# Raw-x distances with a mean-free context, and a three-part square root shared with GpSimd, in a cross-attention and mixture-of-experts kernel

## What was changed

x is no longer normalised ahead of the transposes: raw x is turned, and it is multiplied with a context from which each row's mean has been taken, so that the mean of x drops out. The reciprocal deviation of a row is applied to the product where the squared lengths are added; GpSimd prepares the sum of the two squared lengths (`aab`) for each row. Moments are taken in two halves of 16 rows in place of four quarters; ScalarE copies both halves of a turned tile. The square root's table operation is gone from the costs: the root is c times exp(-0.5 ln c), corrected once as before. The work is in three parts, items 0 to 15, 16 to 39 and 40 to 76, the first two corrected on VectorE and the third on GpSimd; ScalarE takes logarithm and exponential part by part. The context is loaded first on the queue of x, and the zeros of the skewed buffer are written once x has come.

```diff
@@ -16,7 +16,7 @@
 CH = S // QUAD
 W = CH + 1
 CUT = 16
-PARTS = (slice(0, CUT), slice(CUT, CTX))
+PARTS = ((0, CUT), (CUT, 40), (40, CTX))
...
@@ -130,6 +132,8 @@
     inv = place("inv", [P, CTX, W], at=[f_at])
     rest = place("rest", [P, CTX, W], at=[cst_at])
     zeros = place("zeros", [P, W * 16], at=[m_at])
+    ctx_mid = place("ctx_mid", [CTX, B, D], at=[m_at + 4096])
+    aab = place("aab", [P, CH, CTX], at=[(r_at + W * 4 + 31) // 32 * 32])
...
@@ -321,27 +325,29 @@
 
         @block.sync
         def _(sp):
+            sp.dma_start(ctx_sb[:, :, :], ctx.rearrange("b i d -> i b d")).then_inc(ctx_loaded, 16)
             for g in range(4):
                 sp.dma_start(xk[:, 8 * g:8 * g + 8, :], xk_dram[:, 8 * g:8 * g + 8, :]).then_inc(x_loaded[g], 16)
 
             sp.wait_ge(zeros_ready, 1)
+            sp.wait_ge(x_loaded[3], 16)
             for n in range(0, NT, 16):
...
-                sp.wait_ge(cost_ready, part + 1)
+            for part, (lo, hi) in enumerate(PARTS):
+                sp.wait_ge(cost_ready[part], 1)
                 for b in range(B):
                     dst = bass.AP(tensor=cost_skew.tensor, offset=(b * QUAD * NT + lo) * W,
                                   ap=[[(NT + 1) * W, QUAD], [1, (hi - lo) * W]])
                     sp.dma_start(dst, cost[QUAD * b:QUAD * b + QUAD, lo:hi, :].rearrange("p i w -> p (i w)")
                                  ).then_inc(cost_out, 16)
                 sp.wait_ge(cost_out, 16 * B * (part + 1))
-                if part == 1:
+                if hi == CTX:
                     hi = NT
                 sp.dma_start(cst[:, lo:hi, :].rearrange("p t w -> p (t w)"), cost_skew[:, lo * W:hi * W]
-                             ).then_inc(cost_in, 16)
+                             ).then_inc(cost_in[part], 16)
...
@@ -435,11 +442,29 @@
             pool.memset(fill[:, 0:D], 0.0).then_inc(fill_ready, 1)
             pool.iota(fill[:, D:ROW], [[1, 1]], base=DUMP, channel_multiplier=1,
                       allow_small_or_imprecise_dtypes=True).then_inc(fill_ready, 1)
-            for g in range(4):
-                pool.wait_ge(norm_ready, g + 1)
-                for k in range(8 * g + 5, 8 * g + 8):
-                    pool.tensor_scalar(xk[:, k, :], xk[:, k, :], sm[:, 0, k:k + 1], sm[:, 1, k:k + 1],
-                                       ALU.add, ALU.mult).then_inc(xn_pool, 1)
+            pool.wait_ge(row_ready, 1)
+            for h in range(2):
+                pool.wait_ge(norm_ready, h + 1)
+                for k in range(CH // 2 * h, CH // 2 * (h + 1)):
+                    ins = pool.tensor_scalar(aab[:, k, :], aa_row[:, :], sm[:, 9, k:k + 1], None, ALU.add)
+                    if k % 4 == 3:
+                        ins.then_inc(shifted_rows, 1)
+
+            lo, hi = PARTS[2]
+            c, r, d, i = (m[:, lo:hi, 1:W] for m in (cost, root, rest, inv))
+            pool.wait_ge(clipped, 3)
+            pool.wait_ge(inverted, 3)
+            pool.tensor_tensor(r, c, i, ALU.mult).then_inc(refine_step, 1)
+            pool.wait_ge(refine_step, 1)
+            pool.tensor_tensor(d, r, r, ALU.mult).then_inc(refine_step, 1)
+            pool.wait_ge(refine_step, 2)
+            pool.tensor_tensor(d, c, d, ALU.subtract).then_inc(refine_step, 1)
+            pool.wait_ge(refine_step, 3)
+            pool.tensor_tensor(d, d, i, ALU.mult).then_inc(refine_step, 1)
+            pool.wait_ge(refine_step, 4)
+            pool.tensor_scalar(d, d, 0.5, None, ALU.mult).then_inc(refine_step, 1)
+            pool.wait_ge(refine_step, 5)
...
@@ -483,45 +508,37 @@
 
         @block.scalar
         def _(act):
-            act.dma_start(ctx_sb[:, :, :], ctx.rearrange("b i d -> i b d")).then_inc(ctx_loaded, 16)
             act.dma_start(gw[:, :], gate_w).then_inc(weights_loaded, 16)
+            act.wait_ge(fill_ready, 1)
+            act.activation(warm[:, :], tiny[:, :], ACT.Sqrt)
             act.wait_ge(ctx_turned, 1)
             for c in range(KC):
                 act.activation(ctxT[:, c, :, :].rearrange("p b i -> p (b i)"), psC[c][:, 0:B * CTX],
                                ACT.Copy, scale=-2.0).then_inc(ctxT_ready, 1)
 
-            def std(g):
-                act.wait_ge(var_ready, g + 1)
-                act.activation(sm[:, 3, 8 * g:8 * g + 8], sm[:, 2, 8 * g:8 * g + 8], ACT.Sqrt).then_inc(std_ready, 1)
-
             def copy_turned(n):
                 act.wait_ge(turned, n + 1)
                 if n >= 2:
                     act.wait_ge(dist_ready, n - 1)
-                act.activation(xT[:, n % 2, 0, :, :], psT[n % 2][0][:, :, :], ACT.Copy).then_inc(xT_act, 1)
-
-            act.wait_ge(fill_ready, 3)
-
-            std(0)
-            for g in range(4):
-                if g < 3:
-                    std(g + 1)
-                act.wait_ge(norm_ready, g + 1)
-                for k in range(8 * g, 8 * g + 5):
-                    act.activation(xk[:, k, :], xk[:, k, :], ACT.Identity, scale=sm[:, 1, k:k + 1],
-                                   bias=sm[:, 4, k:k + 1]).then_inc(xn_act, 1)
-                copy_turned(2 * g)
-                copy_turned(2 * g + 1)
-
-            for part, rows in enumerate(PARTS):
+                for c in range(KC):
+                    ins = act.activation(xT[:, n % 2, c, :, :], psT[n % 2][c][:, :, :], ACT.Copy)
+                ins.then_inc(xT_act, 1)
+
+            def std(h):
+                s = slice(CH // 2 * h, CH // 2 * (h + 1))
+                act.wait_ge(var_ready, h + 1)
+                act.activation(sm[:, 3, s], sm[:, 2, s], ACT.Sqrt).then_inc(std_ready, 1)
+
+            for n in range(8):
+                copy_turned(n)
+                if n in (2, 6):
+                    std(n // 4)
+
+            for part, (lo, hi) in enumerate(PARTS):
                 act.wait_ge(clipped, part + 1)
-                act.activation(root[:, rows, 1:W], cost[:, rows, 1:W], ACT.Sqrt).then_inc(rooted, 1)
-            for rows in PARTS:
-                act.activation(inv[:, rows, 1:W], cost[:, rows, 1:W], ACT.Ln, bias=tiny[:, :]).then_inc(logged, 1)
-            for part, rows in enumerate(PARTS):
+                act.activation(inv[:, lo:hi, 1:W], cost[:, lo:hi, 1:W], ACT.Ln, bias=tiny[:, :]).then_inc(logged, 1)
                 act.wait_ge(logged, part + 1)
-                act.activation(inv[:, rows, 1:W], inv[:, rows, 1:W], ACT.Exp, scale=-0.5).then_inc(inverted, 1)
...
@@ -625,10 +642,10 @@
         @block.tensor
         def _(pe):
             pe.wait_ge(const_ready, 2)
-            pe.wait_ge(ctx_loaded, 16)
+            pe.wait_ge(centred, 1)
             for c in range(KC):
                 for b in range(B):
-                    mm = pe.transpose(psC[c][:, b * CTX:(b + 1) * CTX], ctx_sb[:, b, c * P:(c + 1) * P],
+                    mm = pe.transpose(psC[c][:, b * CTX:(b + 1) * CTX], ctx_mid[:, b, c * P:(c + 1) * P],
                                       ident[0:CTX, 0:CTX])
             mm.then_inc(ctx_turned, 1)
...
@@ -650,13 +667,10 @@
                               onesb[:, :].unsqueeze(1).to_broadcast([P, 4, P]), start=True, stop=True)
 
             def turn(n):
-                g, h = n // 2, n % 2
-                pe.wait_ge(xn_act, 5 * g + (4 if h == 0 else 5))
-                if h == 1:
-                    pe.wait_ge(xn_pool, 3 * g + 3)
+                h = n % 2
+                pe.wait_ge(x_loaded[n // 2], 16)
                 if n >= 2:
                     pe.wait_ge(xT_act, n - 1)
...
+            def moments(s, ready):
                 me, m2e, mo, m2o = (stats[:, s, i] for i in (1, 2, 4, 5))
                 dve.tensor_tensor(sm[:, 5, s], me, mo, ALU.subtract)
                 dve.tensor_tensor(sm[:, 6, s], m2e, m2o, ALU.add)
@@ -874,15 +885,18 @@
                                               op0=ALU.mult, op1=ALU.add))
                 dve.tensor_scalar(sm[:, 2, s], sm[:, 6, s], 1.0 / D, EPS, ALU.mult, ALU.add).then_inc(ready, 1)
 
-            def statistics(g):
-                dve.wait_ge(x_loaded[g], 16)
-                for k in range(8 * g, 8 * g + 8):
+            def half(h):
+                return slice(CH // 2 * h, CH // 2 * (h + 1))
+
+            def statistics(h):
+                for k in range(CH // 2 * h, CH // 2 * (h + 1)):
+                    if k % 8 == 0:
+                        dve.wait_ge(x_loaded[k // 8], 16)
                     ins = dve.bn_stats(stats[:, k, :], xk[:, k, :])
                 link(ins)
-                moments(g, var_ready)
-
-            def inverse_root(g):
-                s = slice(8 * g, 8 * g + 8)
+                moments(half(h), var_ready)
+
+            def inverse_root(s):
...
                 link(dve.tensor_scalar(t, t, -0.5, 1.5, ALU.mult, ALU.add))
                 link(dve.tensor_tensor(r, r, t, ALU.mult))
 
-            def norms(g):
-                s = slice(8 * g, 8 * g + 8)
+            def norms(h):
+                s = half(h)
                 r, t = sm[:, 1, s], sm[:, 8, s]
-                dve.wait_ge(std_ready, g + 1)
```

(140 more changed lines are left out.)

## The program it belongs to

```python
# x (4, 1024, 256), ctx_1024 (4, 77, 256), all float32
xn = (x - mean(x)) / sqrt(var(x) + 1e-5)                    # over the last axis
for b in range(4):                                          # small = ctx[b], large = xn[b]
    D = sqrt(max(|ctx_i|^2 + |xn_j|^2 - 2 ctx_i . xn_j, 0)) # (77, 1024)
    R[i, j] = D[i, j] + min(R[i-1, j], R[i, j-1], R[i-1, j-1])
    path = backtrack(R)                                     # from (76, 1023) to (0, 0), ties: diagonal first
    expanded[j] += ctx[i]  for (i, j) in path
x = x + expanded
h = layernorm(x)
# gate: softmax over 16 experts, best 2 of 4 groups, best 2 experts, weights of the softmax
x = x + sum over the chosen 2 of silu(h We1 + be1) * (h We3 + be3) We2 + be2, weighted \
      + silu(h ws1 + bs1) * (h ws3 + bs3) ws2 + bs2
```

## Baseline

| what | value |
|---|---|
| time, median of 3 runs | 570.39 us (567.65 to 571.5) |
| profiled execution, its own time | 564.66 us |
| profiled execution, span | 562.7 us |
| busy: TensorE / VectorE / ScalarE / GpSimd | 308.8 / 386.5 / 163.1 / 167.8 us |
| chain of waits, by engine | VectorE 35%, TensorE 30%, DMA 8%, issue 8%, ScalarE 6%, GpSimd 6% |
| forward scan begins / its step 16 begins | 68.63 us / 80.21 us |
| wait of the forward scan before step 16 | 2.52 us |
| mean granted TensorE clock | 0.811 |

### Its profile

One profiled execution on the slowest core, in us unless ns is written; L12 is line 12 of the kernel. 1 busy time (PEld: TensorE's weight loads), 2 busy tenths in 40 slices (PEclk: granted clock), 3 DMA queues, 4 the chain that ended last, 5 costly groups with the idle time before them and its releaser, 6 DMA issues.

```text
span 562.7 us, 9521 instructions
## 1 busy us (share of the span) xinstructions
PE 308.8 (55%) x1852; PEld 207.1 (37%) x1853; DVE 386.5 (69%) x2099; ACT 163.1 (29%) x447; POOL 167.8 (30%) x197
## 2 busy tenths in 40 slices
PE   1175000000000387986978469949999999999100
PEld 1164000000000154522444145537777777677000
DVE  3887889999999649778782043435666666566397
ACT  1355400000000023657023344703444444344000
POOL 2216000000000002210077747542555555455300
PEclk9998555555555589989899869998999999999755
DMA  8300389999950110000039313132554443443499
GB/s 323 129 2 3 74 269 310 257 234 236 256 175 1 63 24 1 1 2 0 0 131 357 111 50 108 68 113 84 160 154 144 144 145 117 127 135 102 160 387 348
DMA packets 48864, 77.44 MB, mean 138 GB/s; under 512 B 7030, under 2 KB 39100, under 8 KB 46783
## 3 DMA queue, kind: packets, MB, share of 16 engines
q1 hardware_dynamic: 41568, 59.92, 36.2%
q0 software_dynamic: 6912, 16.83, 8.5%
q10 hardware_dynamic: 351, 0.33, 0.2%
HBM read 41.50 MB, written 37.64 MB: 141 GB/s over the span
## 4 chain that ended last, share of the span: by engine, by line
DVE 35%; PE 30%; DMA 8%; issue 8%; ACT 6%; POOL 6%; another core or an unknown queue 4%; SPq 1%; DVEq 0%; POOLq 0%; ACTq 0%
PE psT L823 10%; PE psT L833 5%; DVE xk L1263 5%; POOL slot_rows L471 4%; DVE V L1027 3%; PE psD L810 3%; POOL results L479 3%; DVE A L1033 3%; DVE R L995 3%; PE psT L718 3%; DVE M L1001 2%; DVE mask L1023 2%; DVE A L1034 2%; DMA ctx_sb<-in_ctx 2%
## 5 line engine op out<-in xcount | busy, mean ns | idle before, releaser
L479 POOL DMA_INDIRECT results<-ys,idx x80 | 78.7, 984 | 73.5 <-issue 50.0
L649 PE MATMUL psT<-onesb 128*128 128x512 bf16 x24 | 9.0, 550 | 140.6 <-DVE mask L1023 140.6
L823 PE MATMUL psT<-w,xsT 128*128 x320 | 85.2, 390 | 0.0
L471 POOL DMA_INDIRECT slot_rows<-stage,slot x64 | 62.5, 976 | 66.3 <-DVE slot L1184 35.8
L767 PE MATMUL psT<-x2T,sw 128*128 128x512 f32 x128 | 59.6, 616 | 13.0 <-DVE silu L1076 9.1
L462 POOL TENSOR_SCALAR x2n<-xk,sm 128x256 f32<-128x256 f32 x16 | 8.9, 562 | 184.9 <-DVE sm L1058 176.8
L823 PEld LDWEIGHTS psT<-w,xsT 128*128 128x128 f32 x320 | 55.7, 194 | 6.4 <-issue 1.9
L649 PEld LDWEIGHTS psT<-onesb 128*128 128x128 bf16 x24 | 3.1, 133 | 146.0 <-issue 145.5
L1233 DVE TENSOR_TENSOR ys<-psT,b 128x256 f32<-128x256 f32 x80 | 34.0, 425 | 32.5 <-issue 18.9
L833 PE MATMUL psT<-w,hgT 128*128 x160 | 52.4, 409 | 3.0 <-ACT hgT L618 1.8
L1251 DVE TENSOR_TENSOR hb<-psT,b 128x256 f32<-128x256 f32 x80 | 34.0, 425 | 23.9 <-PE psT L823 13.9
(11 more groups left out here) (187 smaller groups left out, 669.0 us busy)
## 6 DMA issues: line engine op xcount, KB each, us to landing
slot_rows<-fill SPq DMA_DIRECT2D x80, 128.5 KB, 6.4
xs<-slot_rows SPq DMA_DIRECT2D x80, 128.5 KB
xk<-in_x SPq DMA_DIRECT2D x8, 1024.0 KB, 10.8
back<-results SPq DMA_DIRECT2D x8, 1024.0 KB, 8.5
out<-xk SPq DMA_DIRECT2D x8, 512.0 KB, 8.7
w<-in_L_ffn_We SPq DMA_DIRECT2D x1, 2048.0 KB, 14.7
b<-in_L_ffn_be SPq DMA_DIRECT2D x2, 1024.0 KB
b<-in_L_ffn_be SPq DMA_DIRECT2D x1, 2048.0 KB
```

The lines of the kernel that those rows point to most:

```text
L471: pool.indirect_dma_start(out=slot_rows, out_offset=bass.IndirectOffsetOnAxis(ap=slot[:, w, T:T + 1], axis=0), in_=stage[:, T % STAGES, w, ...
L479: pool.indirect_dma_start(out=results, out_offset=bass.IndirectOffsetOnAxis(ap=idx[:, u:u + 1], axis=0), in_=ys[:, u, :], in_offset=None, ...
L823: mm = pe.matmul(psH[c % 2], xsT[:, c % 2, k, :], w13f[:, bass.ds(k * E * 2 * I + e, 2 * I)], start=(k == 0), stop=(k == KC - 1))
```

## Timing with the edit

The kernel now needs 2.6% more time.

The changed kernel takes 584.49 us (median of 10 runs, 580.08 to 587.24) against 569.88 us for the kernel before (10 runs): a ratio of 1.0261, 95% interval 1.0222 to 1.0299. It is slower, where 557 us had been forecast. The profiled execution has a span of 581.4 us, 18.7 more than before.

A forecast was written before the change was run, and what follows sets the result against it. The forward scan's last wait was taken as the bound, now part three's read-back at step 40: 93.5 less 80.1, some 13.4 us gained, so 570.4 becomes 557 us, range 551 to 564.

The forecast's parts named there:

- The step that failed: Forward scan: from a start near 56.4 us it would reach step 40 at 78.5, at 0.55 us a step.
- step 40: Forward scan step that needs part three's read-back: forecast to start at 80.1 us, against near 93.5 before.
- part three's arrival: Ahead of step 40 of the scan: corrected on GpSimd by 70.1 us, written and read back by 80.1.
- its trip through DRAM: Writing and reading back part three of the root ahead of step 40: 10 us, against 12.7 for part two before.
- The rival that the prediction named: GpSimd's operations contend with VectorE's correction and scan steps, at three times their price: 584 us; slower by over 1%: 0.05.
- The front end: Stage up to the last sum of squared distances: transposes no longer wait for normalised rows; last sum at 42.6 us, against 52.1.
- The roots: Between sums and scan: six table loads of 1.28 us where there were two; ScalarE's chain ends near 56.4 us.
- the wait of 2.5 us at step 16: Forward scan's last wait before the change, released by part two's read-back; forecast to go, as part two comes in time.

## Review

### Why the prediction was wrong

**Main cause.** The kernel became slower because GpSimd's correction of part three, and the split of the context behind it, ran beside the forward scan, and each GpSimd operation of 1.0 to 3.2 us held the next VectorE operation with two SBUF inputs until it ended (in one of the twelve, until 0.24 us before). The first 7 steps of the scan took 25.5 us in place of 4.0. With part three on VectorE and the split behind the scans, so that nothing ran on GpSimd beside the scan, and all else of the change kept, the kernel took 570.73 us, a ratio of 1.0034 (0.9986 to 1.0081) to the kernel before; the changed kernel took 584.49, a ratio of 1.0261. With only the split moved behind the scans it took 577.98, and with each GpSimd operation cut into four 579.25; the last step of the scan began at 136.5 and 140.8 us there, against 143.8 in the changed kernel and 130.7 before. The later end of the scan, 13.1 us in the profiled executions, is nearly the whole of the 14.6 us between the medians; the rest lies within the intervals.

**The step that failed** is the one that let the scan go on at 0.55 us a step beside GpSimd, from a start near 56.4 to a step 40 at 78.5, with part three's arrival as the only limit. The 0.55 us had been read in a stretch in which GpSimd was idle. In the changed kernel GpSimd was busy beside it, and the first 7 steps took 3.6 us each. Part three's arrival was never awaited: its trip through DRAM took the 10.0 us forecast and ended at 89.5 us, and the scan reached step 40 only at 106.6, without a wait.

**The rival that the prediction named** was contention between GpSimd's long operations and VectorE's steps, at 584 us, and it was the right one; but it was priced as GpSimd slowing down threefold, and a slower kernel was given 1 chance in 20. GpSimd took 16.8 us for part three against the 13.7 forecast, 1.9 of the excess in its multiplication by 0.5 (3.2 us in place of 1.3). The engine that stood still was VectorE. That the rival's 584 us and its step 40 near 107.5 lie so close to the measured 584.49 and 106.6 is luck: it came to them by a late arrival of part three, and nothing waited for that. The trace of before did not show the stall: there GpSimd's long operations, between 43 and 52 us, ran beside VectorE operations with one input in PSUM, and these kept their 0.97 us for four.

The Trainium skill states the rule, in "SBUF — State Buffer", section "Who interferes with whom": a VectorE instruction with two SBUF inputs contends with a GpSimd instruction that reads SBUF, whoever issues first keeps the shared port for the whole instruction, and the other fully blocks. The trace agrees: a minimum of two SBUF inputs took 2.54 us under a GpSimd operation of 2.72 and 0.18 us without one, and cutting the operations to 0.8 us cut the blocked ones to 0.75 to 0.85. The trace differs under GpSimd's multiplication by 0.5, whose blocked neighbours came free before its recorded end, by 0.24 of 3.22 us in one piece and by 0.4 to 0.5 of some 0.9 to 1.1 us in four; there the measurement decides.

**The front end** was mis-sized. The last sum was put at 42.6 us and came at 49.92, against 52.09 before. The prediction priced the moments but put the new rows of two squared lengths that GpSimd prepares at nothing: 16 of them take 7.51 us, and VectorE stood idle for 7.0 us ahead of its sums until they came, nearly the whole of the 7.3 us that were missing. Only the last four sums were released by TensorE instead, 0.15 us after the last row: its last two tiles of products took 4.54 us at a granted clock of 0.50 (1.2 GHz), after 4 us in which it had worked for 0.7, where the kernel before took 2.41 at 1.00 (2.4 GHz). The gain of 9.5 us became 2.2.

**The roots** were nearly right. Six table loads of 1.28 us came, the first of them ahead of the last sum; the chain on ScalarE took 12.7 us from the last sum on, against 13.8 forecast, and the scan began 13.0 us after that sum, against 13.8. The Trainium skill, "ScalarE: Activation LUTs", section "Table sets: the hidden batching unit", lists a set that holds both logarithm and exponential, so that one load would do; in this program each change of function has a load of its own, 1283 ns each, and the measurement decides.

**Why nothing was left of the gain without the overlap.** With part three on VectorE the scan began 2.5 us later than before (71.1 against 68.63) and saved the wait of 2.5 us at step 16. The earlier last sum was spent in the roots: from it to the last correction 19.9 us went by (50.79 to 70.65), against 15.4 before (52.09 to 67.47), with three more table loads of 1.28 us (five against two) and a fifth VectorE operation in each correction in that stretch.

### What to carry to other kernels

Before moving work to GpSimd, look at what VectorE does in the same stretch: a chain of short operations with two SBUF inputs is the worst neighbour, since each can wait for the end of a whole GpSimd operation, and many small operations cost the chain almost as much as a few long ones (19 us of loss against 21.5). Work that was merely queued behind the moved part (here the split, 7 us) is moved into the stretch as well. A step time read from a trace holds only with the neighbours that it had there.

### What the runs showed of the hardware that was not expected

A short GpSimd operation that adds a per-partition scalar costs nearly as much as a longer one: 77 elements per partition took 0.49 us, where 256, with an addition and a multiplication, took 0.55 in the kernel before. Operations on two tensors show less of it: cut into four, those of 2.7 to 2.8 us took 3.2 in all.

After the scans TensorE, idle for 141 to 156 us until 16 warm-up matmuls, was granted different clocks in the same stage. A clock of 1.00 is 2.4 GHz and 0.50 is 1.2 GHz; a mean between them mixes stretches at both. The windows of the 12 us from the first gather on (us, busy time and instructions of TensorE, its weight loads, VectorE, ScalarE, GpSimd, then granted clock, DMA share, GB/s), of the kernel before and of the one with part three on VectorE, which reach the stage at the same time:

```profile
204.70:216.70 12.00, 9.60 (x60) 6.24 (x61) 9.65 (x30) 2.54 (x4) 1.09 (x2) 0.86 0.00 0
```

```profile
204.70:216.70 12.00, 10.68 (x56) 6.31 (x56) 9.30 (x29) 2.12 (x4) 0.66 (x2) 0.72 0.00 1
```

The changed kernel had 0.61 there, the one with the split moved 0.86, the one with GpSimd's operations cut into four 0.71. The weight loads of the gather spread over 26.7 us in the kernel before, 29.0 at 0.72 and 29.9 at 0.61. The 3 us are part of the 5.6 by which the profiled span grew behind the scans; one profiled execution of each cannot say whether the change has a share in them. Averaged over whole executions, the granted clock of the changed kernel was 0.775 to 0.789 in twelve, that of the kernel before 0.798 to 0.805 in the seven taken with the experiments. By my estimate 13.2 us more of scan at 0.50 would bring the 0.811 of the profiled kernel before to about 0.80 only; what lowers it further is open.
